# Turning the image back into tokens ahead of the tap means, with VectorE's and GpSimd's work on tokens, halves and tables reordered

## The edit

On TensorE, `turn_back` moves ahead of the tap means. On VectorE, the copies of tokens 2 and 3 into `feat` move from behind `mean_terms` to ahead of the four casts to `xn_hi`. On GpSimd, the four subtractions for `xn_lo`, which all stood ahead of the first table, are now done two ahead of table 4 and two ahead of table 7, and the waits for VectorE's copies of the tokens stand ahead of tables 8 and 12 instead of the first table. No instruction is added or taken away but these waits.

```diff
--- before.py
+++ after.py
@@ -57,6 +57,7 @@
 NEAR_FIRST = {7: (0, "sim0"), 9: (0, "sim1"), 11: (0, "turn"), 13: (0, "count"), 16: (0, "mix"), 19: (1, "sim0"), 22: (1, "sim1")}
 NEAR_SECOND = {0: "turn", 2: "count", 4: "mix"}
 KEYS_AFTER = [3, 4, 5, 6]
+LOWER_FROM = [4, 7]
 
 
 def near_start(tile):
@@ -639,16 +640,16 @@
             keep_clock(12)
             pe.wait_ge(S["xn_ready"], 4)
             pe.wait_ge(S["xn_dve"], 4)
+            for n in range(4):
+                if n == 3:
+                    pe.wait_ge(S["feat_act"], 1)
+                turn_back(n, "ft_ready")
 
             for t in range(TILES):
                 for ci in range(CH):
                     ins = mm(small[:, 16 + t * TAPS:16 + (t + 1) * TAPS], xn[:, ci, t * P:(t + 1) * P], cv_mean[:, ci, :],
                              start=(ci == 0), stop=(ci == CH - 1))
             ins.then_inc(S["mk_ready"], 1)
-            for n in range(4):
-                if n == 3:
-                    pe.wait_ge(S["feat_act"], 1)
-                turn_back(n, "ft_ready")
             pe.wait_ge(S["m_ready"], 1)
             pe.wait_ge(S["feat_act"], 2)
             pe.wait_ge(S["feat_dve"], 2)
@@ -931,6 +932,9 @@
             norm_mean(1)
             norm_var(1)
             norm_apply(1)
+            for n in (2, 3):
+                dve.wait_ge(S["ft_ready"], n + 1)
+                V.tensor_copy(feat[:, 2 * n:2 * n + 2, :].rearrange("p t c -> p (t c)"), ps[:, TOK_BANK + n % 3, :]).then_inc(S["feat_dve"], 1)
             dve.wait_ge(S["xn_ready"], 4)
             dve.wait_ge(S["xn_dve"], 4)
             for n in range(4):
@@ -952,9 +956,6 @@
             for rng, count, q, means in of_table:
                 last = V.tensor_tensor(mean_terms[rng, 0:count, q, 2:4], means, mean_terms[rng, 0:count, q, 0:2], ALU.subtract)
             last.then_inc(S["m_ready"], 1)
-            for n in (2, 3):
-                dve.wait_ge(S["ft_ready"], n + 1)
-                V.tensor_copy(feat[:, 2 * n:2 * n + 2, :].rearrange("p t c -> p (t c)"), ps[:, TOK_BANK + n % 3, :]).then_inc(S["feat_dve"], 1)
             dve.wait_ge(S["mt_ready"], 1)
             V.tensor_copy(mean_terms_t[:].rearrange("p i n -> p (i n)"),
                           ps[:, TOK_BANK + 2, :].bitcast(F16)[:, 0:mean_terms_t.shape[1] * P]).then_inc(S["mt_copied"], 1)
@@ -1246,17 +1247,23 @@
 
             G.memset(res_odd[:], 0.0).then_inc(S["res_cleared"], 1)
 
-            for n in range(4):
+            def lower(n):
                 ph, hh = divmod(n, 2)
                 pool.wait_ge(S["hi_ready"], n + 1)
                 G.tensor_tensor(part(xn_lo, hh, ph), by_block(xn, hh, ph), part(xn_hi, hh, ph), ALU.subtract).then_inc(S["lo_ready"], 1)
             pool.wait_ge(S["feat_act"], 2)
-            pool.wait_ge(S["feat_dve"], 2)
 
             def table(n):
                 a, ch = n // 2, n % 2
+                if n == 8:
+                    pool.wait_ge(S["feat_dve"], 1)
+                if n in LOWER_FROM:
+                    for k in range(2):
+                        lower(2 * LOWER_FROM.index(n) + k)
                 if n in (3, 11):
                     pool.wait_ge(S["f_mixed_ready"], 1 if n == 3 else 2)
+                if n == 12:
+                    pool.wait_ge(S["feat_dve"], 2)
                 if n >= GR:
                     pool.wait_ge(S["f_lo_ready"], n - GR + 1)
                 if a % 2 == 0:
```

## The program it belongs to

```python
x = x + _L0_conv_ref(_gn(x), ...)   # windowed attention over 8x8 windows, stride 4
x = x + _L1_conv_ref(_gn(x), ...)
...
def _L1_conv_ref(local_feat, global_feat, pos, W, conv_w, conv_b, ln_gamma, ln_beta):
    norm = feat / jnp.maximum(jnp.linalg.norm(feat, axis=-1, keepdims=True), 1e-12)
    A = jnp.einsum('bnc,cc,bcm->bnm', norm, W, jnp.swapaxes(norm, 1, 2))
    top_A = jnp.argmax(A.reshape(b, n, t, nd), axis=-1)     # best pixel of each image row
    top_feat = local_feat[..., top_A]
    y = conv_general_dilated(x, conv_w, ...) + conv_b       # 7 taps along the rows, by channel
    ln = (y - mu) * lax.rsqrt(var + LN_EPS) * ln_gamma + ln_beta
    act = jnp.where(ln >= 0, ln, NEG_SLOPE * ln)
    return jnp.mean(act, axis=1)                            # over the 26 output rows
```

## Baseline

| what | value |
|---|---|
| time, median of 3 runs | 398.68 us |
| profiled execution, time | 399.02 us |
| its span, slowest core (core 1) | 397.2 us |
| spans of the 8 cores | 385.0 to 397.2 us |
| busy PE / DVE / ACT / POOL | 90% / 71% / 68% / 40% |
| granted TensorE clock, core 1 / the other cores | 0.936 / 0.948 to 0.968 |

### One profiled run, no edit

How to read it: one execution, slowest core, us unless ns; L and a number is a source line. 1 busy time by engine, 2 the same in 40 slices (tenths; PEclk the granted TensorE clock), 3 DMA queues, 4 the chain that set the end, 5 groups by cost and what they waited for, 6 DMA issues and landing times.

```text
span 397.2 us, 7477 instructions; the slowest of 8 cores (385.0 to 397.2 us)
## 1 busy us (share of the span) xinstructions
PE 358.6 (90%) x2731; PEld 212.0 (53%) x2731; DVE 283.4 (71%) x646; ACT 271.2 (68%) x791; POOL 160.7 (40%) x154
## 2 busy tenths in 40 slices
PE   5599999999999998889899999999998979998965
PEld 5464467676666765779243244454453434554434
DVE  2576378677777765487479978887879686878771
ACT  1243397675765755303965669999999897999980
POOL 0460000000000000004899503568868686688872
PEclk9955599999999999998679999999999999999988
DMA  6330001112020110110000000000000000000000
GB/s 131 115 66 15 0 2 30 30 26 54 2 55 8 22 29 2 28 28 0 2 1 0 0 0 3 0 2 14 1 15 0 14 2 13 0 17 0 14 2 26
DMA packets 5683, 7.64 MB, mean 19 GB/s; under 512 B 1025, under 2 KB 3716, under 8 KB 5646
## 3 DMA queue, kind: packets, MB, share of 16 engines
q1 hardware_dynamic: 5646, 7.16, 7.9%
HBM read 2.44 MB, written 1.05 MB: 9 GB/s over the span
## 4 chain that ended last, share of the span: by engine, by line
PE 49%; ACT 31%; DVE 13%; issue 3%; DMA 2%; SPq 1%; DVEq 0%
ACT junk L1198 13%; ACT z_ring L1210 8%; PE ps L675 6%; PE ps L382 5%; PE ps L384 4%; PE ps L383 4%; PE ps L577 4%; PE ps L743 3%; DVE z_ring L1032 3%; PE ps L671 2%; DMA x_pix<-in_x 2%; PE ps L551 2%; PE ps L516 2%; PE ps L538 2%; PE ps L422 2%
## 5 line engine op out<-in xcount | busy, mean ns | idle before, releaser
L1032 DVE SCALAR_TENSOR_TENSOR z_ring<-ps,ssq,rows_bc 128x256 f32<-128x256 f32 x208 | 86.3, 477 | 2.0 <-DVE ssq L1025 0.2
L1198 ACT ACTIVATE junk<-ps 128x256 f16<-128x256 f32 x208 | 80.9, 466 | 7.9 <-PE ps L733 7.6
L1286 POOL TENSOR_TENSOR acc<-z_ring,acc 128x512 f32<-128x512 f32 x59 | 74.9, 1269 | 24.1 <-ACT z_ring L1210 19.0
L1252 POOL TENSOR_TENSOR xn_lo<-xn,xn_hi 128x512 f16<-128x512 f32 x4 | 5.0, 1268 | 152.2 <-DVE xn_hi L938 152.2
L1210 ACT ACTIVATE z_ring<-z_ring 128x1024 f32<-128x1024 f32 x52 | 60.0, 1159 | 1.1 <-DVE z_ring L1032 1.1
L1198 ACT ACTIVATION_READ_ACCUMULATOR junk<-ps 128x1 f32 x208 | 57.6, 291 | 0.0
L730 PE MATMUL ps<-big,ot 128*128 128x512 f16 x104 | 39.5, 380 | 6.0 <-DVE z_ring L1032 6.0
L731 PE MATMUL ps<-big,ot 128*128 128x512 f16 x104 | 39.4, 379 | 0.0
L743 PE MATMUL ps<-z_ring,ident 128*128 128x256 f32 x116 | 32.0, 410 | 6.3 <-DVE total L1012 6.2
L1083 ACT ACTIVATE big<-ps,own_rows 128x448 f16<-128x448 f32 x28 | 16.2, 630 | 25.6 <-PE ps L384 25.6
L743 PEld LDWEIGHTS ps<-z_ring,ident 128*128 128x128 f32 x116 | 23.7, 207 | 13.6 <-issue 8.2
(11 more groups left out here) (210 smaller groups left out, 847.6 us busy)
## 6 DMA issues: line engine op xcount, KB each, us to landing
z_ring<-z_ring SPq DMA_DIRECT2D x7, 256.0 KB, 4.0
x_pix<-in_x SPq DMA_DIRECT2D x4, 256.0 KB, 4.8
res_even<-z_ring SPq DMA_DIRECT2D x4, 256.0 KB, 4.0
out<-out_sb SPq DMA_DIRECT2D x8, 128.0 KB, 2.1
feat<-in_w_qkv SPq DMA_DIRECT2D x1, 768.0 KB, 8.9
res_odd<-z_ring SPq DMA_DIRECT2D x3, 256.0 KB, 4.0
feat<-in_w_out SPq DMA_DIRECT2D x4, 64.0 KB, 2.5
group_avg<-in_group_avg SPq DMA_DIRECT2D x1, 128.0 KB
```

The source lines that it names most:

```text
L1032: last = V.scalar_tensor_tensor(z_ring[:, slot, u, at], ps[:, pair_bank(2 * p + u), at], ssq[:, slot, 2, n:n + 1], rows_bc[:, 0, :], ALU.m ...
L1198: last = A(junk[:, g % 4 * 2 + o, :], ps[:, pair_bank(g), o * C:(o + 1) * C], ACT.Square, accum_out=ssq[:, g // 2 % ZR, 0, n:n + 1])
L1286: G.tensor_tensor(acc[:, u, :], *terms, ALU.add).then_inc(S["l_added"], 1)
```

## On the chip

New time over old: 1.0191, so slower.

The kernel after the change takes 404.68 us, the median of 5 runs (404.18 to 405.84); the kernel before, run beside it, takes 398.70 us. The change costs 6.0 us; the ratio is 1.0191, with a 95% interval of 1.013 to 1.0252.

The account below looks back on a forecast made before the run. It took the chain from normalised image (near 182 us) to first table as the bound: 189.6 + 2.7 + 1.4 = 193.7 us, 2.2 us later, perhaps 1.3. Taking 1.5 us net loss, it predicted 400.2 us, 80% range 397.9 to 402.0 us.

Parts of the forecast that it names:

- the copies leave the end of VectorE's sequence: Before the first table: token copies (1.50 us) leave VectorE's end, tap-means work ends it; first table 2.2 us later, or 1.3.
- the mean terms take 2.7 us, as before: On VectorE after its casts end near 189.6 us: making the mean terms fills 2.7 us, then 1.4 us to first table.
- The casts to `xn_hi`, which the prediction put at 3.34 us: On VectorE, after its copies from about 185.5 us: casting takes 3.34 us, until about 189.6 us, before the mean terms.
- GpSimd starts its tables 5 us sooner: GpSimd begins tables at about 185 us instead of 190, with 4.96 us of subtractions still to do between them.
- the lead buys little: GpSimd's earlier start gains little in the tables, because TensorE waited for GpSimd by almost nothing.
- the slow phase of TensorE may move out of the tables: Strongest opposing case: longer idle ahead of tables moves TensorE's slow clock forward; up to 5 us back, time about 395.7 us.
- the way back that the prediction named: The same opposing case: slow clock leaves the tables, up to 5 us come back against the 2 lost.

## Looking back

### Why the prediction was wrong

The prediction was 400.2 us, 1.5 us slower, with a range of 397.9 to 402.0 us; the kernel took 404.7 us. The direction was right and the size was not.

**The main cause.** VectorE makes the mean terms in ten instructions of about 0.16 us each. Since the change they run beside GpSimd's multiplications and subtractions of 1.1 to 1.3 us each, and six of the ten wait inside their own time for one of these: on every core each of the six ended within 0.04 us of the end of a GpSimd instruction. The ten fill 7.1 us instead of 1.3 us, between the tap means and the first table, where TensorE has nothing else to do. When only an operand of each of the ten was moved to PSUM, with GpSimd as busy as ever, they took 1.2 us, the first table came 11.7 us after the normalised image instead of 17.6 us, and the median core went from 399.0 to 389.9 us. When GpSimd was made to stand still for them, it was 11.7 us and 389.6 us.

The Trainium skill, page "SBUF — State Buffer", section "Who interferes with whom", says that a VectorE instruction with two SBUF inputs contends with a GpSimd instruction that reads SBUF, that casts between SBUF tensors can contend as well when their operands meet some conditions, and that a reduction never does. The traces agree on all three: subtractions up to 1232 ns instead of 155 to 174 ns, casts of 64x12 at 1162 ns on average instead of 164 ns, the reduction at 620 ns both alone and beside GpSimd.

**The step that the copies leave the end of VectorE's sequence, the mean terms end it, and the first table comes 2.2 us later, nearer 1.3 us if the turning back runs at the full clock: right, once the hold-up is taken away.** With the hold-up removed in either way the first table came 11.7 us after the image, against 10.1 us before, 1.6 us later. The turning back did run at the full clock (granted clock 1.00, 1.95 us for its 16 transposes on core 4).

**The step that the mean terms take 2.7 us, as before: this step failed.** It took a duration from a stretch in which GpSimd was idle into one in which it is not. From the end of the casts to the end of the mean terms it was 8.3 us; the ten alone went from 1.3 to 7.1 us. The casts to `xn_hi`, which the prediction put at 3.34 us, took 3.80 us; they ran beside GpSimd's work before the change as well, and two of the four took 1.37 us there instead of 0.42 us. That was the sign to be seen in the kernel before.

**The step that GpSimd starts its tables 5 us sooner, and that the lead buys little: right as far as it went.** On the slowest core it started 2.9 us after the image, against 9.1 us before, 6.2 us sooner, and TensorE had waited for almost nothing of GpSimd's. But the lead was priced as a gain near zero and not as a cost; it is GpSimd's work in the new place of the mean terms that holds VectorE up. It needs no new order on GpSimd: with TensorE's and VectorE's parts of the change alone the first table came 17.1 us after the image and the time was 403.1 us.

**The step that the slow phase of TensorE may move out of the tables, and up to 5 us come back: in part, and it hides the size.** In most of the profiled executions a core reaches the transition 6 to 7 us behind the others and sets the time. On such a core the stage from the first table to the first pair of rows took 41.6 us before, 40.2 us after, and 43.4 us with the means in PSUM. With and without the hold-up the clock was 0.50 for about 17 us from near 188 us on, and the tables, which begin 5.9 us sooner after the image without it, then run through more of that phase: of the 5.9 us, 3.2 us are lost again in the tables. So removing the hold-up gained only 3.4 to 3.6 us in the time (404.7 to 401.3 and 401.1 us).

On the late core the account from the kernel before to the kernel after is: image to first table 10.3 to 17.6 us, +7.3; tables 41.6 to 40.2 us, −1.4; the rest 164.2 to 164.5 us, +0.4; arrival at the transition 1.2 us earlier; together 5.1 us, the difference of the spans (397.2 and 402.3 us). The medians of the time differ by 6.0 us. The kernel with the means in PSUM stays 3.1 us above the one before in the time; in the spans of one late core of each it is 2.4 us, made of 1.4 us of order, 1.8 us more in the tables, 0.1 us in the rest and an arrival 0.9 us earlier.

On the median core removing the hold-up gained 9 us, and only 5.9 us of them are the first table. In the profiled executions the tables went from 41.1 to 39.5 us and the rest from 165.9 to 163.2 (operand in PSUM) and 163.8 us (GpSimd standing still), where the granted clock differed: on core 0 it was 0.50 from 182 to 202 us with the hold-up and from 180 to 190 us with GpSimd standing still. Against the kernel before, whose tables took 42.7 us, some 3 us come back there, more than the 1.6 us by which the first table is later; so the way back that the prediction named is seen on the median core, which without the hold-up takes 1.2 us less than before (389.6 and 389.9 against 390.8 and 391.1 us). Why TensorE's slow phase begins and ends when it does on each core was not tried.

### What to carry to other kernels

Before VectorE's instructions are moved, ask what GpSimd does in their new place: beside GpSimd's instructions of 1.2 us on SBUF, an instruction of 0.16 us with its operands in SBUF can take 1.2 us, and it shows as busy time, not as a wait. So compare the duration of equal instructions, between two stretches and within one group. Keep short, critical VectorE steps out of GpSimd's busy stretches, or put an input of theirs in PSUM, which was enough here. Where one late core sets the time, read the median core and the stages of each core as well: here a hold-up of 5.9 us on every core was worth 9 us on the median core and 3.5 us in the metric.

### What was not expected of the hardware

- An instruction either passes in its usual time or waits for the end of GpSimd's, and it hits about every second one: of the ten on core 4, four took about 0.16 us and six 1.0 us or more. GpSimd was not slowed by these ten: its subtractions took 1.14 to 1.16 us and its multiplications 1.26 to 1.28 us beside them, and 1.15 and 1.27 us beside the ten that read PSUM. Beside the large casts to `xn_hi` its multiplications took 1.45 us.
- It is decided by tenths of a microsecond: with GpSimd's part of the change alone, GpSimd's first table began 0.34 us after the first cast on one core, and the ten took 4.35 us; on another core of the same execution it began 1.05 us after it, and they took 1.2 us.
- A single core of eight can be 6 to 7 us late through a longer stretch at clock 0.50 in the first 50 us. The kernel before took 392.8 to 394.9 us in 7 of 25 executions, in which no core's span was over 3.4 us above the median one, and 396.5 to 399.1 us in the other 18, in which one was 3.8 to 7.3 us above it.
